# Dequantised weights in three half tiles, weights fetched by halves, low-rank factors of two layers resident

**Trace summary.** One profiled execution on the slowest core, in us unless ns is written; L12 is line 12 of the kernel. 1 busy time (PEld: TensorE's weight loads), 2 busy tenths in 40 slices (PEclk: granted clock), 3 DMA queues, 4 the chain that ended last, 5 costly groups with the idle time before them and its releaser, 6 DMA issues.

```text
span 1853.3 us, 28969 instructions; the slowest of 8 cores (1838.0 to 1853.3 us)
## 1 busy us (share of the span) xinstructions
PE 1636.4 (88%) x8816; PEld 776.3 (42%) x8816; DVE 1017.4 (55%) x1793; ACT 823.7 (44%) x1437; POOL 638.8 (34%) x672
## 2 busy tenths in 40 slices
PE   5899999999889889898978999699977999889994
PEld 2454455544444344443433444344433444434442
DVE  1675434445656556556665366654384654844575
ACT  4572214434433343434465455454452554535552
POOL 0000000003564565656423333443325343443334
PEclk9899999999989899998999999899998999989997
DMA  7581201115565675766665000500024000420004
GB/s 228 176 258 58 69 1 58 58 57 146 177 191 143 180 220 157 213 196 196 204 219 179 1 1 24 193 12 1 1 69 159 1 1 11 138 80 1 1 24 159
DMA packets 70324, 197.33 MB, mean 106 GB/s; under 512 B 14112, under 2 KB 14112, under 8 KB 70176
## 3 DMA queue, kind: packets, MB, share of 16 engines
q1 hardware_dynamic: 35808, 98.17, 16.4%
q0 software_dynamic: 29760, 80.54, 14.2%
q10 hardware_dynamic: 4608, 16.78, 2.9%
HBM read 141.67 MB, written 54.53 MB: 106 GB/s over the span
## 4 chain that ended last, share of the span: by engine, by line
PE 53%; DVE 18%; issue 10%; DMA 8%; POOL 6%; ACT 4%; DVEq 1%; ACTq 0%; POOLq 0%; SPq 0%
PE PQf L735 7%; PE AV L679 6%; PE AV L602 5%; PE PQf L758 5%; DMA sct<-scT 4%; PE AV L735 4%; PE PQf L643 4%; PE AV L643 3%; DVE yA L989 3%; PE AV L758 2%; POOL tw L473 2%; PE PQf L634 2%; DVE xr L980 2%; PE AV L634 2%; DVE bn L815 2%
## 5 line engine op out<-in xcount | busy, mean ns | idle before, releaser
L679 PE MATMUL AV<-RK,ptr 128*128 128x512 bf16 x1056 | 266.5, 396 | 26.7 <-ACT xr L1187 26.2
L441 POOL DMA_DIRECT2D qwt<-qwT x48 | 28.8, 600 | 449.5 <-PE AV L679 422.0
L501 POOL TENSOR_TENSOR gTA<-yA 128x512 bf16<-128x512 f32 x96 | 99.6, 1039 | 229.7 <-ACT yA L1143 229.6
L1165 ACT COPY ptr<-PT 128x512 bf16<-128x512 bf16 (+3 forms) x144 | 78.1, 542 | 182.5 <-PE PT L668 182.3
L679 PEld LDWEIGHTS AV<-RK,ptr 128*128 128x128 bf16 x1056 | 99.7, 101 | 130.1 <-issue 44.8
L501 POOL TENSOR_TENSOR gTB<-xr 128x512 bf16<-128x512 f32 x96 | 114.6, 1200 | 112.9 <-DVE xr L980 112.7
L643 PE MATMUL PQf<-RK,qT 128*128 128x512 bf16 (+2 forms) x528 | 128.5, 388 | 7.9 <-DVE qT L877 6.0
L735 PE MATMUL PQf<-hTbA,RK 128*128 128x512 bf16 x512 | 126.8, 395 | 4.0 <-ACT hTfB L1233 4.0
L473 POOL TENSOR_TENSOR tw<-tw,sct 128x512 f32<-128x512 f32 x96 | 122.9, 1281 | 17.1 <-DMA sct<-scT 15.3
L735 PE MATMUL PQf<-hTbB,RK 128*128 128x512 bf16 x512 | 120.9, 379 | 0.0
L980 DVE TENSOR_SCALAR xr<-PQf,b1c 128x512 f32<-128x512 f32 x64 | 47.3, 743 | 133.5 <-PE PQf L735 133.5
(11 more groups left out here) (199 smaller groups left out, 3211.5 us busy)
## 6 DMA issues: line engine op xcount, KB each, us to landing
qwt<-qwT POOLq DMA_DIRECT2D x48, 512.0 KB, 4.9
sct<-scT POOLq DMA_DIRECT2D x96, 256.0 KB, 4.8
xr<-x ACTq DMA_DIRECT2D x32, 512.0 KB, 4.9
xr<-x SPq DMA_DIRECT2D x32, 512.0 KB, 5.0
x2s<-xr SPq DMA_DIRECT2D x32, 512.0 KB, 5.3
wfs<-wst POOLq DMA_DIRECT2D x48, 256.0 KB, 4.6
RK<-wfs SPq DMA_DIRECT2D x6, 2048.0 KB, 15.1
h0s<-x2nT SPq DMA_DIRECT2D x32, 256.0 KB, 4.7
```

What stands on the lines that cost most here:

```text
L501: g.tensor_tensor(out=sl(gT[e], m, 512), in0=ya, in1=ya, op=ALU.mult).then_inc(g_sq, 1)
L679: mm = t.matmul(AV1[:, h * 512:(h + 1) * 512], lhsT=ptr[:, (k % 2) * 512 + b * 128:(k % 2) * 512 + (b + 1) * 128], rhs=val(c, b, h), start ...
L1165: a.copy(out=ptr[:, (k % 2) * 512:(k % 2) * 512 + w * 128], in_=PT[y % 2][:, 0:w * 128]).then_inc(a_pt, 1)
```

**Old kernel.**

| what | value |
|---|---|
| time, median of 3 runs | 1860.38 us (1853.15 to 1861.67) |
| profiled execution | 1854.87 us, span 1853.3 us on the slowest core |
| spans of the 8 cores | 1838.0 to 1853.3 us |
| busy: PE, DVE, ACT, POOL | 1636.4, 1017.4, 823.7, 638.8 us |
| chain that ended last | PE 53%, DVE 18%, issue 10%, DMA 8%, POOL 6%, ACT 4% |

**Reference program.**

```
# one causal attention layer, then 3 blocks of two quantised linear layers
x = x + ln(attn(ln(x), Wq, Wk, Wv, Wo))
x = x + ln(ffn(ln(x), qweights, scales, biases, lora_a, lora_b, gamma, beta))

def ffn(h):                      # 6 layers of 1024 x 1024, low rank 32
    for blk in range(3):
        y = qlora(h, 2*blk);  y = gelu(layernorm(y, gamma, beta))
        h = qlora(y, 2*blk + 1) + h
    return h
def qlora(x, l):                 # q int32 in 0..15, one scale for 16 inputs
    w = (q[l] / 7.5 - 1) * repeat(scale[l], 16, axis=1)
    return x @ w.T + bias[l] + (x @ la[l].T) @ lb[l].T
```

**Change tried.** The 128 x 1024 buffer `tw` becomes three buffers of 128 x 512, used in turn by half tiles; GpSimd starts a half when VectorE has finished the half three before it. Conversion is done by halves; a half of the quantised weights is fetched again after that half's product, where a whole tile was fetched after its conversion. VectorE's last pass of even layers is done by halves. The factors of two layers are held at once, at partitions 0 and 32 or 64 and 96: each half of the output columns has its own copy of `la`. Buffers are rearranged for this (`b1row` lies in the space of `wst` and `pr`, with two more waits; `rsum` is a ring of 8 tiles, with one).

```diff
-        hTbA, hTbB, qwt, tw, sct, wst0, wst1, RK7 = views(
+        hTbA, hTbB, qwt, tw0, tw1, sct, wst0, wst1, RK7 = views(
...
+        lab = EO(nc.sbuf_tensor("lab", [128, 1536], BF16))
+        tw2 = EO(nc.sbuf_tensor("tw2", [128, 512], F32))
+        TW = (tw0, tw1, tw2)
...
-                    g.dma_start(out=lab[0:R, 0:1024], in_=la_h[l]).then_inc(d_lab, 16)
-                    g.dma_start(out=lab[0:R, 1024:2048], in_=lbT_h[l]).then_inc(d_lab, 16)
+                    for h in range(2):
+                        p0 = 64 * (l % 2) + 32 * h
+                        g.dma_start(out=lab[p0:p0 + R, 0:1024], in_=la_h[l]).then_inc(d_lab[l % 2], 16)
+                        g.dma_start(out=lab[p0:p0 + R, 1024:1536],
+                                    in_=lbT_h[l][:, h * 512:(h + 1) * 512]).then_inc(d_lab[l % 2], 16)
...
                 load_lab(0)
+                load_lab(1)
                 for k in range(NL * NJ):
-                    g.wait_ge(d_qw, 16 * (k + 1))
-                    if k:
-                        g.wait_ge(v_ws, k)
-                    g.tensor_scalar(out=tw[:], in0=qwt[:], scalar1=1.0 / 7.5, scalar2=-1.0, op0=ALU.mult,
-                                    op1=ALU.add).then_inc(g_tw, 1)
-                    g.wait_ge(g_tw, 3 * k + 1)
-                    if k + 1 < NL * NJ:
-                        load_q(k + 1)
                     for h in range(2):
+                        u = 2 * k + h
+                        th = TW[u % 3][:]
+                        if u >= 3:
+                            k3, h3 = divmod(u - 3, 2)
+                            if (k3 // NJ) % 2:
+                                g.wait_ge(v_pq, pq_lw[k3, h3] + 1)
+                            elif h3:
+                                g.wait_ge(v_ws, k3 + 1)
+                            else:
+                                g.wait_ge(v_cen, 8 * (k3 // 16) + k3 % NJ + 1)
+                        g.wait_ge(d_qw[h], 16 * (k + 1))
+                        g.tensor_scalar(out=th, in0=sl(qwt, h, 512), scalar1=1.0 / 7.5, scalar2=-1.0, op0=ALU.mult,
+                                        op1=ALU.add).then_inc(g_tw, 1)
                         g.wait_ge(d_sc[h], 16 * (k + 1))
-                        th = sl(tw, h, 512)
+                        g.wait_ge(g_tw, 2 * u + 1)
                         g.tensor_tensor(out=th, in0=th, in1=sl(sct, h, 512), op=ALU.mult).then_inc(g_tw, 1)
                         if k + 1 < NL * NJ:
-                            g.wait_ge(g_tw, 3 * k + 2 + h)
+                            load_q(k + 1, h)
+                            g.wait_ge(g_tw, 2 * u + 2)
                             load_s(k + 1, h)
                     if k:
                         store_w(k - 1)
-                    if k % NJ == NJ - 1 and k + 1 < NL * NJ:
-                        g.wait_ge(p_pq, pq_lw[k, 1] + 1)
+                    if k and k % NJ == 0 and k // NJ + 1 < NL:
+                        g.wait_ge(p_pq, pq_lw[k - 1, 1] + 1)
                         load_lab(k // NJ + 1)
...
-                            t.matmul(bank, lhsT=lab[0:R, (k % NJ) * 128:(k % NJ + 1) * 128],
-                                     rhs=lab[0:R, 1024 + h * 512:1024 + (h + 1) * 512],
-                                     start=True, stop=True).then_inc(p_pq, 1)
+                            p0 = 64 * (l % 2) + 32 * h
+                            t.matmul(bank, lhsT=lab[p0:p0 + R, (k % NJ) * 128:(k % NJ + 1) * 128],
+                                     rhs=lab[p0:p0 + R, 1024:1536], start=True, stop=True).then_inc(p_pq, 1)
...
-                        v.wait_ge(g_tw, 3 * k + 3)
...
+                            v.wait_ge(g_tw, 4 * k + 2 * h + 2)
...
-                            v.tensor_scalar(out=wbf[k % 2][:], in0=tw[:], scalar1=nmw[:, k % 2:k % 2 + 1], scalar2=None,
-                                            op0=ALU.add).then_inc(v_ws, 1)
+                            for h in range(2):
+                                v.tensor_scalar(out=wbf[k % 2][:, h * 512:(h + 1) * 512], in0=TW[(2 * k + h) % 3][:],
+                                                scalar1=nmw[:, k % 2:k % 2 + 1], scalar2=None,
+                                                op0=ALU.add).then_inc((v_cen, v_ws)[h], 1)
```

More of the change, by code:

```diff
@@ L188, in build @@
         d_h0 = [sem("d_h0%d" % i) for i in range(2)]
-        d_qw = sem("d_qw")
+        d_qw = [sem("d_qw%d" % i) for i in range(2)]
         d_sc = [sem("d_sc%d" % i) for i in range(2)]
-        d_lab = sem("d_lab")
+        d_lab = [sem("d_lab%d" % i) for i in range(2)]
         d_ws = [sem("d_ws%d" % i) for i in range(2)]
@@ L200, in build @@
             "v_b1", "v_nm", "v_er", "v_s1", "v_x2", "v_s2", "v_x2n"))
-        v_wv, v_mw, v_ws = (sem(n) for n in ("v_wv", "v_mw", "v_ws"))
+        v_wv, v_mw, v_cen, v_ws = (sem(n) for n in ("v_wv", "v_mw", "v_cen", "v_ws"))
         v_y, v_z, v_h, v_lo, v_mv, v_s3, v_o = (sem(n) for n in (
@@ L241, in build @@
         nmx = EO(nc.sbuf_tensor("nmx", [128, NT], F32))
-        rsum = EO(nc.sbuf_tensor("rsum", [128, NT * NJ], F32))
+        rsum = EO(nc.sbuf_tensor("rsum", [128, 8 * NJ], F32))
         def views(*specs):
@@ L253, in build @@
         RK = [RK0] + [EO(nc.sbuf_tensor("RK%d" % c, [128, 8192], BF16)) for c in range(1, NG - 1)]
-        hTbA, hTbB, qwt, tw, sct, wst0, wst1, RK7 = views(
+        hTbA, hTbB, qwt, tw0, tw1, sct, wst0, wst1, RK7 = views(
             [("hTbA", 4096, BF16), ("hTbB", 4096, BF16)],
-            [("qwt", 1024, I32), ("tw", 1024, F32), ("sct", 1024, F32), ("wst0", 1024, BF16), ("wst1", 1024, BF16)],
+            [("qwt", 1024, I32), ("tw0", 512, F32), ("tw1", 512, F32), ("sct", 1024, F32), ("wst0", 1024, BF16), ("wst1", 1024, BF16)],
             [("RK7", 8192, BF16)])
@@ L265, in build @@
             [("SR", 9 * 512, F32)])
-        wst, gTA, gTB, qT, pr, ptr, x2n = views(
-            [("wst", 4096, F32)], [("gTA", 4096, BF16), ("gTB", 4096, BF16)],
+        wst, b1pad, b1row, gTA, gTB, qT, pr, ptr, x2n = views(
+            [("wst", 4096, F32)], [("b1pad", 2048, F32), ("b1row", 1024, F32)], [("gTA", 4096, BF16), ("gTB", 4096, BF16)],
             [("qT", 4096, BF16), ("pr", 2048, BF16), ("ptr", 1024, BF16), ("x2n", 1024, BF16)])
@@ L272, in build @@
                                    [("x2nT", 2048, BF16)])
-        b1row, lab = views([("b1row", 1024, F32)], [("lab", 2048, BF16)])
+        lab = EO(nc.sbuf_tensor("lab", [128, 1536], BF16))
         wbf = (wst0, wst1)
+        tw2 = EO(nc.sbuf_tensor("tw2", [128, 512], F32))
+        TW = (tw0, tw1, tw2)
         qS = EO(nc.sbuf_tensor("qS", [128, 1024], BF16))
@@ L353, in _ @@
                         q.dma_start(out=tcol[:], in_=tcol_h).then_inc(d_cols, 16)
+                q.wait_ge(a_wc, 40)
                 for b in range(3):
@@ L438, in _, with load_q @@
             def _(g):
-                def load_q(k):
+                def load_q(k, h):
                     l, j = divmod(k, NJ)
-                    g.dma_start(out=qwt[:], in_=qwT_h[l, j * 128:(j + 1) * 128, :]).then_inc(d_qw, 16)
+                    g.dma_start(out=sl(qwt, h, 512), in_=qwT_h[l, j * 128:(j + 1) * 128, h * 512:(h + 1) * 512]
+                                ).then_inc(d_qw[h], 16)
                 def load_s(k, h):
@@ L456, in _ @@
                 g.wait_ge(p_av, final[NS - 2] + 1)
-                load_q(0)
-                load_s(0, 0)
-                load_s(0, 1)
+                for h in range(2):
+                    load_q(0, h)
+                    load_s(0, h)
                 load_lab(0)
+                load_lab(1)
                 for k in range(NL * NJ):
-                    g.wait_ge(d_qw, 16 * (k + 1))
-                    if k:
-                        g.wait_ge(v_ws, k)
-                    g.tensor_scalar(out=tw[:], in0=qwt[:], scalar1=1.0 / 7.5, scalar2=-1.0, op0=ALU.mult,
-                                    op1=ALU.add).then_inc(g_tw, 1)
-                    g.wait_ge(g_tw, 3 * k + 1)
-                    if k + 1 < NL * NJ:
-                        load_q(k + 1)
-                    for h in range(2):
+                    for h in range(2):
+                        u = 2 * k + h
[11 more added lines that the diff above has]
+                                        op1=ALU.add).then_inc(g_tw, 1)
@@ L685, in _ @@
                         k = prep_at[s]
-                        t.wait_ge(d_lab, 32 * (k // NJ + 1))
+                        l = k // NJ
+                        t.wait_ge(d_lab[l % 2], 64 * (l // 2 + 1))
                         for h in range(2):
                             bank = pq(pq_lw[k, h])
-                            t.matmul(bank, lhsT=lab[0:R, (k % NJ) * 128:(k % NJ + 1) * 128],
-                                     rhs=lab[0:R, 1024 + h * 512:1024 + (h + 1) * 512],
-                                     start=True, stop=True).then_inc(p_pq, 1)
+                            p0 = 64 * (l % 2) + 32 * h
```

(16 more changed lines are left out.)

**Effect.** Change in run time: -2.3%.

| | before | after |
|---|---|---|
| time, median of 4 runs each | 1857.73 us | 1813.73 us (1813.55 to 1815.60) |
| ratio to before | | 0.9766 (95% interval 0.9739 to 0.9793) |
| profiled execution, slowest span | 1854.87 us, 1853.3 us | 1813.86 us, 1812.3 us |
| spans of the 8 cores | 1838.0 to 1853.3 us | 1797.0 to 1812.3 us |

The account below looks back on a forecast made before the run. The prediction took TensorE to carry the weight stage, held back mostly by a loop of one buffer. It took 12 us from the factors and 8 from the buffer loop, 20 us off 1860.4, so 1840 us, range 1824 to 1856.

Parts of the forecast that it names:

- What bounds the stage: Feed-forward weight stage, 436 to 905 us: TensorE carries it, 419.75 of 469 us matmul, held back mostly by one buffer.
- The sum: Weight stage: at the attention stage's 93.4% busy share, the same matmuls need 449 us, so about 20 us to win.
- Its split: Of the 20 us off in the weight stage, 12 come from the factors and 8 from the buffer loop.
- The way to slower: GpSimd waits for quantised halves fetched after the product: 0.4 us in 48 tiles, 19 us back, 1880 us; slower 0.08.

**Why the prediction had the direction and missed the size.**

The main cause of the 44 us is that GpSimd's dequantisation no longer runs in turn with VectorE. Before, each waited for the other; VectorE stood 74.7 us (median core) for GpSimd's product, and held TensorE. With three half tiles that wait is 2.7 us, and the stage that makes the weights takes 452.9 us where it took 489.7. With GpSimd's old one-buffer loop and the whole handover put back into the changed kernel, the stage is 484.2 us and the kernel 1850.35: 31 of the 37 us are lost. With half tiles kept and only the wait put back that stops GpSimd from running ahead, it is 468.7 and 1833.79: 16 us are lost. Six kernels that hold two layers' factors were timed (the changed one and five variants). In these the stage follows the time that VectorE stood for weight tiles, for GpSimd's products and for the stores of finished tiles together (median core): 452.9 and 452.8 us at 17 and 18, 462.6 at 50, 468.7 and 474.3 at 65 and 66, 484.2 at 79.

- **What bounds the stage.** The forecast said that TensorE carries it and that a loop of one buffer holds it back. Right: the loop removed, TensorE's idle time fell from 46.5 to 29.3 us, and VectorE's wait nearly vanished, as forecast.
- **The sum.** This step failed. It held TensorE's matmul time fixed, raised the busy share to 93.4%, and got 20 us. The share came out as taken (423.1 of 452.9 us), though it was borrowed from another stage and nothing shows that to be more than luck; the idle time fell by 17.2 us. But the busy time of the same matmuls fell as well, by 19.3 us, and the forecast had 0 for it. Two things make this up, as far as modelled ends of matmuls allow to say.
  About 10 us are the low-rank products: the two of a tile now start together and take 0.32 us where they took 0.53, in 48 tiles. The forecast read the new places of the factors only as a saved wait.
  About as much is the clock. Busy time before was partly time at the lower clock: behind stalls the granted clock fell to 0.62 to 0.74, and a fully busy 8 us had 36 matmuls in it and not 50. Counted where TensorE was busy, the price fell from 18.5 to 8.7 us on the median core (19.3 to 11.2 on core 3, where busy time fell by 19.6).
  The Trainium skill, "TensorE: Matmul & The Clock Gate", section "HAM oscillation — how this bites in real kernels", describes the same for the clock: waits between tiles let it fall, and each next tile starts slow. The slices here agree: 4.37 us of idle time in one slice of 8 us, 0.62 to 0.74 in the three behind it.
  No run changed the clock or the pairing by itself, so what each is worth to the stage stays open. With the pairing and the resident factors but the old loop, TensorE's busy time was 11.4 us less and the stage only 5.5.
- **Its split.** 12 us were put down to the factors and 8 to the buffers. This step failed too. Two layers' factors on chip with the old loop gave 0.3% (1850.35 us, ratio 0.9969), for TensorE's wait only moved, from the factors to ScalarE and VectorE; three half tiles with the factors of one layer at a time gave 1.0% (1837.09 us, ratio 0.9901), and there TensorE's wait for factors grew from 8.6 to 23.3 us. Together they gave 2.3%. The two waits lay over each other: with one taken away, the other still holds TensorE. In the changed kernel holding a second layer's factors is worth up to 16 us of the stage (469.3 against 452.9); part of that may be that the variant without it needs four transfers a layer where the kernel before needs two.
- **What also counted.** VectorE took the first half while GpSimd still made the second. In the old loop that alone was worth 9.9 us of the stage (484.2 to 474.3; 1839.22 us, ratio 0.9922); the forecast had not named it. With GpSimd a tile ahead, taking both halves at once left the stage at 452.8 us where it was 452.9 (ratio 0.9806 against 0.9766, with overlapping intervals).
- **The way to slower.** The forecast feared 0.4 us more wait for quantised halves in each of 48 tiles, 19 us. A wait came, mostly another one: in the stage GpSimd's waits for quantised weights rose from 6.3 to 18.5 us on the median core, and those for scales from 14.5 to 36.6; all its waits for transfers rose from 19.6 to 53.4. They do not show in VectorE's wait for its product, which is 2.7 us, since GpSimd was ahead.
- **Elsewhere.** The feed-forward stage, whose code did not change, is 3.9 us shorter (875.5 to 871.6 us). The variants lie at 871.6 to 874.1. Why was not tried.

**What to carry to other kernels.**

Where a helper engine and a consumer take turns on one buffer, let the helper be a whole turn ahead, even if its own work gets dearer; if there is no room, hand over in parts. Size such a gain by the slices with a low clock as well as by idle time: a stall of TensorE was paid here a second time in matmuls that read as busy. Ask also whether the change makes the matmuls themselves cheaper: copies of a small factor at other partitions let two small products start together here. Two waits that met at the same engine were worth less one by one than together here (0.3% and 1.0% against 2.3%), so try them together.

**What the runs showed of the hardware.**

Running ahead has a price on VectorE that the old loop could not show, since GpSimd always stood still then. VectorE's pass that takes out the mean took 18.1 us for 24 tiles before; in halves it takes 30.7. The splitting itself is some 3 us of that (0.88 us for an undisturbed pair below against 0.75 for a whole). Two groups of the view by lines, core 3 (busy us, mean ns, idle before), of before and of after:

```profile
L960 DVE TENSOR_SCALAR wst<-tw,nmw 128x1024 bf16<-128x1024 f32 x24 | 18.1, 754 | 2.6
```

```profile
L977 DVE TENSOR_SCALAR wst<-tw,nmw 128x512 bf16<-128x512 f32 x48 | 30.7, 680 | 3.1 <-DVE nmw L972 0.7
```

Timelines of the changed kernel on core 3 show when: a pair of halves takes 0.88 us while GpSimd only issues transfers, and 2.02 us beside GpSimd's conversion and product. Of the 48 halves 22 had no arithmetic of GpSimd beside them and took 0.47 to 0.59 us each; the longest beside it took 1.53.

```profile
602.90 0.61 POOL L450 DMA_DIRECT2D sct<-scT  x1 [1.26 <-issue]
603.50 0.78 POOL L455 DMA_DIRECT2D wfs<-wst  x1
```

```profile
603.29 0.88 DVE L977 TENSOR_SCALAR wst<-tw,nmw 128x512 bf16<-128x512 f32 x2
```

```profile
623.97 2.02 DVE L977 TENSOR_SCALAR wst<-tw,nmw 128x512 bf16<-128x512 f32 x2
```

```profile
623.65 0.64 POOL L484 TENSOR_SCALAR tw<-qwt 128x512 f32<-128x512 int32 x1
624.44 1.27 POOL L488 TENSOR_TENSOR tw<-tw,sct 128x512 f32<-128x512 f32 x1
```

The Trainium skill, "GPSIMD Engine Reference", section "1. Specifications", says that GpSimd's interfaces to the on-chip memory are shared with VectorE, with contention where a VectorE instruction runs in a two-port mode or has two inputs there. The times agree with contention for this pass, which has one tensor as input there; in which mode it runs, no run shows. VectorE had idle time in the stage (busy 301.4 of 453.3 us); what the price costs the kernel no run tried.

A transfer that GpSimd issues after a wait for its own last product comes 0.57 us behind it in the kernel before, where one that need not wait follows at once in the changed kernel. First a row of the kernel before, then two of the changed kernel (timeline, core 3); there the first issue behind a product has no such wait:

```profile
650.38 0.66 POOL L445 DMA_DIRECT2D sct<-scT  x1 [0.57 <-POOL tw L473]
```

```profile
625.65 0.59 POOL L445 DMA_DIRECT2D qwt<-qwT  x1
626.28 0.61 POOL L450 DMA_DIRECT2D sct<-scT  x1
```
